# A fused embedding and attention kernel: the Performer stage written as straight code, with the next batch's work between this batch's products

## The edit

The loop over batches is written out four times. The norm is cut into `moment`, `variances` and `normed`: the moments of the next batch's tiles stand on VectorE between the key features and values of this batch, the variances behind them, and the normalized tiles between the query features. TensorE transposes the next batch's tiles between the contexts and the reads, makes its query columns ahead of the transposes of this batch's result and its key columns behind them, ahead of the projection; ScalarE's copies follow that order. The last batch does no norm for a following one.

```diff
@@ -752,7 +752,6 @@
 PAIR = 2 * DV
 KERNEL_EPS = 1e-3
 QK_SCALE = 1.0 / math.sqrt(math.sqrt(D))
-PERF_ITEMS = 4 + 4 + 2 * TB + TB + 12 + 2 + 2 * TB + TB
 
 
 class PerformerWeights:
@@ -796,20 +795,49 @@
 
             @block.vector
             def _(dve):
-                own = InOrder(dve, dve_own, NORM_STEPS + 2 * TB)
-                ring = Ring(dve, banks, filled, taken, PERF_ITEMS)
+                own = InOrder(dve, dve_own)
+                ring = Ring(dve, banks, filled, taken, 0)
                 dve.sem_inc(taken, len(banks))
-                norm_rows(nc, dve, own, z, lambda s: h[:, s, :], 0)
+
+                def row(b, s):
+                    return h[:, b * TB + s, :]
+
+                def moment(b, s):
+                    own.count(nc.vector.bn_stats(z.stats[:, s, :], row(b, s)))
+
+                def variances(b):
+                    own.wait()
+                    for s in range(TB):
+                        own.count(nc.vector.bn_aggr(z.mv[:, s, :], z.stats[:, s, :]))
+                    own.wait()
+                    own.step(nc.vector.tensor_scalar(z.rstd[:, :], z.mv[:, :, 1], EPS, None, ALU.add))
+                    nc.vector.reciprocal(z.rstd[:, :], z.rstd[:, :]).then_inc(z.var_ready, 1)
+
+                def normed(b, s):
+                    if s == 0:
+                        dve.wait_ge(z.rstd_ready, b + 1)
+                        if b >= 1:
+                            dve.wait_ge(z.psum_ready, b)
+                    nc.vector.tensor_scalar(z.xn[:, s, :], row(b, s), z.mv[:, s, 0:1], z.rstd[:, s:s + 1],
+                                            ALU.subtract, ALU.mult).then_inc(z.xn_ready, 1)
+
+                def columns(dst):
+                    for half in range(2):
+                        for c in range(2):
+                            src = ring.get()
+                            ring.take(nc.vector.tensor_scalar(dst[:, half, c * HALF:(c + 1) * HALF], bank[0:CH, src, 0:HALF],
+                                                              QK_SCALE, None, ALU.mult))
+
+                for s in range(TB):
+                    moment(0, s)
+                variances(0)
+                for s in range(TB):
+                    normed(0, s)
                 dve.wait_ge(set_up, 4)
-                with dve.Fori(0, B) as b:
-                    own.turn(b, NORM_STEPS)
-                    ring.turn(b)
-                    for i, dst in enumerate((qT, kT)):
-                        for half in range(2):
-                            for c in range(2):
-                                src = ring.get()
-                                ring.take(nc.vector.tensor_scalar(dst[:, half, c * HALF:(c + 1) * HALF], bank[0:CH, src, 0:HALF],
-                                                                  QK_SCALE, None, ALU.mult))
+                columns(qT)
+                columns(kT)
+                for b in range(B):
+                    ahead = b + 1 < B
                     for s in range(TB):
                         for half in range(2):
                             src = ring.get()
@@ -817,18 +845,23 @@
                                                               KERNEL_EPS, ALU.max, ALU.add))
                         src = ring.get()
                         ring.take(nc.vector.tensor_copy(v[:, s, 0:H * DV].rearrange("p (h c) -> p h c", h=H)[:, :, 0:D], bank[:, src, 0:C].rearrange("p (h d) -> p h d", h=H)))
+                        if ahead:
+                            moment(b + 1, s)
+                    if ahead:
+                        variances(b + 1)
                     for j in range(PAIRS):
                         for c in range(2):
                             src = ring.get()
                             ring.take(nc.vector.tensor_scalar(qpT[:, j, c * HALF:(c + 1) * HALF], bank[:, src, 0:HALF], 0.0, KERNEL_EPS,
                                                               ALU.max, ALU.add))
+                        if ahead and j >= 1:
+                            normed(b + 1, j - 1)
                     for part in range(2):
                         src = ring.get()
                         got = of_three(src)
                         dst = ctx[:, part * 3 * PAIR:(part + 1) * 3 * PAIR].rearrange("p (j c) -> p j c", j=3)
                         nc.vector.tensor_copy(dst[0:M, :, 0:DV], got[0:M, :, 0:DV])
                         ring.take(nc.vector.tensor_copy(dst[M:P, :, DV:], got[M:P, :, DV:PAIR]))
-                    norm_rows(nc, dve, own, z, lambda s: h[:, following(b) * TB + s, :], b + 1)
                     for s in range(TB):
                         for part in range(2):
                             src = ring.get()
@@ -838,45 +871,53 @@
                             ring.take(nc.vector.tensor_tensor(dst, got[:, :, :, 0:D], recip[:, :, :].unsqueeze(3).to_broadcast([P, 3, 2, D]),
                                                               ALU.mult))
                             ring.done()
+                    if ahead:
+                        columns(qT)
+                        columns(kT)
                     for s in range(TB):
                         src = ring.get()
-                        row = h[:, b * TB + s, :]
-                        ring.take(nc.vector.tensor_tensor(row, row, bank[:, src, 0:C], ALU.add))
-                    ring.done()
-                    ring.ended()
-                    own.ended()
+                        ring.take(nc.vector.tensor_tensor(row(b, s), row(b, s), bank[:, src, 0:C], ALU.add))
 
             @block.scalar
             def _(act):
                 root(nc, act, z, 0)
                 act.wait_ge(z.psum_ready, 1)
                 copy_transposed(nc, bank, z.xT, z.xT_ready)
-                with act.Fori(0, B) as b:
-                    root(nc, act, z, b + 1)
+                for b in range(B):
+                    if b + 1 < B:
+                        root(nc, act, z, b + 1)
+                        act.wait_ge(z.psum_ready, b + 2)
+                        copy_transposed(nc, bank, z.xT, z.xT_ready)
                     act.wait_ge(aT_psum, b + 1)
                     copy_transposed(nc, bank, aT, aT_ready)
-                    act.wait_ge(z.psum_ready, b + 2)
-                    copy_transposed(nc, bank, z.xT, z.xT_ready)
 
             @block.tensor
             def _(pe):
-                ring = Ring(pe, banks, filled, taken, PERF_ITEMS)
-                pe.wait_ge(z.xn_ready, TB)
-                transpose_rows(nc, pe, lambda s, k: z.xn[:, s, k * CH:(k + 1) * CH], ident, bank, z.psum_ready)
+                ring = Ring(pe, banks, filled, taken, 0)
+
+                def turn(b):
+                    pe.wait_ge(z.xn_ready, TB * (b + 1))
+                    transpose_rows(nc, pe, lambda s, k: z.xn[:, s, k * CH:(k + 1) * CH], ident, bank, z.psum_ready)
+
+                def columns(i):
+                    for half in range(2):
+                        for c in range(2):
+                            dst = ring.free()
+                            for k in range(2):
+                                at = i * C + half * CH
+                                ins = nc.tensor.matmul(bank[0:CH, dst, 0:HALF], w[rows_of(k), k, at:at + CH], z.xT[rows_of(k), k, c * HALF:(c + 1) * HALF],
+                                                       start=(k == 0), stop=(k == 1))
+                            ring.fill(ins)
+
+                turn(0)
                 pe.wait_ge(set_up, 4)
-                with pe.Fori(0, B) as b:
-                    ring.restart(b)
-                    pe.wait_ge(z.xT_ready, b * COPIES + COPIES)
-                    for i in range(2):
-                        for half in range(2):
-                            for c in range(2):
-                                dst = ring.free()
-                                for k in range(2):
-                                    at = i * C + half * CH
-                                    ins = nc.tensor.matmul(bank[0:CH, dst, 0:HALF], w[rows_of(k), k, at:at + CH], z.xT[rows_of(k), k, c * HALF:(c + 1) * HALF],
-                                                           start=(k == 0), stop=(k == 1))
-                                ring.fill(ins)
-                    ring.arrived(8)
+                pe.wait_ge(z.xT_ready, COPIES)
+                columns(0)
+                columns(1)
+                made = ring.n
+                for b in range(B):
+                    ahead = b + 1 < B
+                    ring.arrived(made)
                     for s in range(TB):
                         for half in range(2):
                             dst = ring.free()
@@ -886,15 +927,14 @@
                             ins = nc.tensor.matmul(bank[:, dst, 0:C], z.xT[rows_of(k), k, s * P:(s + 1) * P], w[rows_of(k), k, 2 * C:],
                                                    start=(k == 0), stop=(k == 1))
                         ring.fill(ins)
-
+                    made = ring.n
                     for j in range(PAIRS):
                         at = (j % 3) * P
```

(20 more changed lines are left out.)

## The program it belongs to

```python
h = h + _L0_attn_ref(_layernorm(h, axis=-1), w_qkv, b_qkv, w_proj, b_proj, projection)

def _L0_attn_ref(x, w_qkv, b_qkv, w_proj, b_proj, projection):
    qkv = x @ w_qkv.T + b_qkv                     # q, k, v: 12 heads of 16
    ...
    qp = relu(einsum('bhnd,md->bhnm', q * data_normalizer, projection)) + KERNEL_EPS
    kp = relu(einsum('bhnd,md->bhnm', k * data_normalizer, projection)) + KERNEL_EPS
    k_sum = kp.sum(axis=2)
    d_inv = 1.0 / einsum('bhnm,bhm->bhn', qp, k_sum)
    context = einsum('bhnm,bhnd->bhmd', kp, v)
    out = einsum('bhnm,bhmd->bhnd', qp, context) * d_inv[..., None]
    ...
    return out @ w_proj.T + b_proj
```

## The kernel as it stood

| what | value |
|---|---|
| time, median of 3 runs (lowest to highest) | 2328.84 us (2322.32 to 2333.43) |
| profiled execution: its time, its span | 2331.74 us, 2330.0 us |
| TensorE matmul, busy | 1777.5 us, 76% |
| VectorE, busy | 1274.7 us, 55% |
| ScalarE, busy | 883.9 us, 38% |
| mean granted clock of TensorE, whole run | 0.828 of full speed |
| Performer stage, 604 to 821 us: matmul, VectorE, ScalarE busy | 186.95, 115.06, 13.53 us of 217 |
| granted clock in that stage; in the 9.5 us before its first product | 0.96; 0.50 |

### Its profile

One profiled execution on the slowest core, in us unless ns is written; L12 is line 12 of the kernel. 1 busy time (PEld: TensorE's weight loads), 2 busy tenths in 40 slices (PEclk: granted clock), 3 DMA queues, 4 the chain that ended last, 5 costly groups with the idle time before them and its releaser, 6 DMA issues. The chain is left out here.

```text
span 2330.0 us, 49563 instructions
## 1 busy us (share of the span) xinstructions
PE 1777.5 (76%) x19286; PEld 1376.8 (59%) x19287; DVE 1274.7 (55%) x2702; ACT 883.9 (38%) x1819; POOL 406.1 (17%) x404
## 2 busy tenths in 40 slices
PE   8999956656788857999984099984884669962895
PEld 8999922312576634344444099973564569962794
DVE  6565559589455466777735022224886665543232
ACT  6555535254000033677762033324441224411341
POOL 0000005326000020000001612221000445503121
PEclk9999968879799978899995599997787555575898
DMA  5110000000000015112106211114110230024112
GB/s 173 35 31 19 1 13 0 0 1 0 1 0 0 0 33 130 26 44 49 38 4 249 68 45 51 51 40 107 17 29 6 68 69 0 2 70 189 43 50 91
DMA packets 115081, 107.30 MB, mean 46 GB/s; under 512 B 53091, under 2 KB 104352, under 8 KB 114338
## 3 DMA queue, kind: packets, MB, share of 16 engines
q1 hardware_dynamic: 107970, 92.18, 14.4%
q0 software_dynamic: 6720, 13.80, 1.8%
q10 hardware_dynamic: 288, 0.00, 0.0%
HBM read 78.78 MB, written 34.67 MB: 49 GB/s over the span
## 5 line engine op out<-in xcount | busy, mean ns | idle before, releaser
L374 PE MATMUL img_out<-img_w,img_feat 128*128 128x192 f32 x1728 | 284.8, 329 | 12.5 <-ACT img_feat L352 9.2
L374 PEld LDWEIGHTS img_out<-img_w,img_feat 128*128 128x128 f32 x1728 | 284.3, 192 | 12.4 <-ACT img_feat L352 8.8
L1271 DVE TENSOR_REDUCE att_peak<-att_bank 128x1 f32<-128x512 f32 x240 | 153.2, 683 | 40.1 <-PE att_bank L1378 38.7
L1325 ACT ACTIVATE att_probs<-att_bank 128x512 f32<-128x512 f32 x240 | 132.1, 611 | 71.2 <-PE att_bank L1390 71.0
L297 DVE SCALAR_TENSOR_TENSOR img_rest<-img_x,img_back,img_whole 128x1024 f32<-128x1024 f32 x60 | 77.0, 1283 | 119.9 <-ACT img_whole L339 119.9
L448 POOL TENSOR_TENSOR txt_read<-txt_state,txt_c_row 128x1536 f32<-128x1536 f32 x32 | 110.0, 3437 | 167.5 <-DVE txt_state L516 167.5
L1378 PE MATMUL att_bank<-values_k,values_q 96*128 96x512 bf16 x480 | 122.9, 321 | 9.4 <-DVEq L1264 6.4
L615 PE MATMUL txt_bank<-txt_read,all_ident 128*128 128x512 f32 x192 | 103.5, 681 | 32.5 <-POOL txt_read L448 32.4
L1390 PE MATMUL att_bank<-values_q,values_k 99*128 99x512 bf16 x480 | 114.3, 304 | 1.9 <-ACT att_probs L1325 1.0
L516 DVE TENSOR_TENSOR_SCAN txt_state<-txt_decay,txt_bank 128x1536 f32<-128x1536 f32 x32 | 107.3, 3352 | 1.1
L1876 PE MATMUL moe_slots_bank<-moe_w,moe_slots_hT 128*128 x576 | 101.8, 327 | 0.7 <-DVE moe_slots_y L1812 0.7
(11 more groups left out here) (431 smaller groups left out, 4015.2 us busy)
## 6 DMA issues: line engine op xcount, KB each, us to landing
moe_w<-in_moe_w SPq DMA_DIRECT2D x16, 576.0 KB
ffn_w<-in_ffn_w SPq DMA_DIRECT2D x16, 576.0 KB
qk_rows<-qk_parts SPq DMA_DIRECT2D x8, 720.0 KB, 6.2
values_q<-qk_rows SPq DMA_DIRECT2D x72, 80.0 KB, 2.8
values_k<-qk_rows SPq DMA_DIRECT2D x72, 80.0 KB, 3.1
img_x<-in_x SPq DMA_DIRECT2D x20, 256.0 KB, 2.9
moe_x_rows<-in_moe_blank SPq DMA_DIRECT2D x1, 4632.0 KB, 17.0
moe_slots_x<-moe_x_rows SPq DMA_DIRECT2D x48, 96.5 KB, 1.9
```

The costliest lines, as they stand in the source:

```text
L374: ins = nc.tensor.matmul(out[:, t, 0:C], feat[:, g % RING, part, t * P:(t + 1) * P], w[:, k, :], start=(k == 0), stop=(k == KTILES - 1))
L1271: ring.take(nc.vector.tensor_reduce(peak[:, j, s, 0:1], bank[:, slot, :], AX.X, ALU.max))
L1325: ring.take(nc.scalar.activation(probs[:, m % KEEP, j, 0:UNIT], bank[:, slot, :], ACT.Exp, scale=float(D) ** -0.5))
```

## A guess before measuring

The prediction took TensorE to bound the Performer stage: 18.5 us from waits in three transitions plus 2.4 us from the last batch, 20.9 us off 2328.8, with 0.6 us back, gives about 2308.5 us, range 2301 to 2317 us.

## On the chip

The kernel now needs 0.53% less time.

The changed kernel took 2315.66 us (median of 10 runs, 2307.09 to 2320.18) beside 2324.89 us of the kernel before (2320.0 to 2333.43, 10 runs). The two medians lie 9.2 us apart; the ratio of the two is put at 0.9947, 95% interval 0.9928 to 0.9965, which is about 12 us less. On a second chip it was 2311.38 us beside 2326.54 us, ratio 0.9952 (0.9923 to 0.998).

The account below looks back on a forecast made before the run.

Parts of the forecast that it names:

- The waits: Performer stage: independent matmuls of the next batch fill TensorE's six waits, 6.15 us in each of three transitions, 18.5 us together.
- The last batch: Performer stage, batch without follower: keeps its own waits, sheds unused norm (1.12) and unused transposes (1.29), 2.4 us.
- the norm between the query features: VectorE in the Performer stage: normalizing five tiles there (1.54 us) holds TensorE up by at most 0.2 us a batch.
- Later stages should only shift: Stages behind the Performer stand behind a barrier and should only shift; no change in their length was counted.
- the way to lose: Performer stage: mean clock 0.86, not 0.96, would add about 21 us, back to about 2329 us; chance of slower 0.03.

## Review

### Why the range held and the sum was wrong

The measured 2315.66 us lies in the forecast range of 2301 to 2317 us, near its slow end, and the direction was right. The forecast of 20 us less, to 2308.5 us, was the sum of one term that was too small and another that was missing. They have opposite signs, so the range held in part by luck: the stage that was changed gained more than was forecast, and two later stages gave half of it back.

**Main cause of the measured outcome.** The change shortened the Performer stage by 27 to 29 us (219.2 us from barrier to barrier before, 190.4 and 191.8 us in two traces of the changed kernel). Some 22.5 us of that came by giving TensorE the next batch's matmuls where it had waited. Then 9.3 to 9.6 us came back in the recurrent stage, which lies far behind and which the change does not touch: it went from 238.9 to 248.2 and 248.5 us, because its hardware loop of tiny matmuls then took 3.99 us a turn in place of 3.76. Written out four times, the Performer's code pushed that loop to another place in TensorE's instruction stream. With 63 idle semaphore increments put ahead of the loop, a turn took 3.76 us again, the stage 237.8 us, and the kernel 2302.11 us against 2311.38 us of the changed kernel on the same chip. With the same 63 behind the loop it stayed at 3.99 us.

**The waits.** Six waits of TensorE per batch, 6.15 us together, were to vanish in the three transitions from one batch to the next. They did, and TensorE had no idle time in those transitions. But a transition (start of one batch's key features to that of the next) went from 51.2 to 43.7 us, 7.5 us less and not 6.15. The mis-sized term is the price of a stop. The idle time in a row counts from the modelled end of the last matmul, and the next one starts ahead of that end when nothing holds it: after the change each group of matmuls starts about 0.16 us before the end of the group ahead (640.77 + 0.83 = 641.60, and the next group starts at 641.44). The reads of the contexts took 3.58 + 3.59 us in two pieces around a wait, and 6.84 us in one piece, 0.33 us less beside the wait itself. The Trainium skill says in Perfetto Trace Analysis, section Summary: the profiler window per engine type, that TensorE's reported end is an estimate; the overlap of 0.16 us agrees with it. Over six stops the difference is about 1.4 us a batch, 0.2 us a stop.

**A gain that was not in the sum.** In the third transition before, TensorE was granted half of its clock (0.50 from 757.2 to 763.8 us) and its transposes took 2.28 and 2.36 us in place of 1.30 and 1.29, which made that transition 53.7 us in place of 51.2. After the change no transition held such a stretch (1.00 from 625 to 784 us in both traces), so 2.5 us of the stage's gain are the clock. That the vanished waits kept the clock up is likely but not shown: the stretch stood behind waits like those of the transitions ahead of it, which ran at 1.00.

**Straight code.** With the loops over batches only written out and the order kept, a batch took 50.4 us, the stage 216.9 us and the kernel 2329.23 us (one run, beside 2328.14 us before). So nearly all of the gain is that of the order, and straight code is some 2.3 us of it.

**The last batch.** It was to shed 2.4 us, the norm ahead of its reads (1.12) and the unused transposes (1.29). In the first trace it shed about 3.4 us to the end of its projection: the wait ahead of the result's transposes also fell, from 1.45 to 0.65 us, as VectorE no longer had the norm to do ahead of the reads. In the second trace the projection ran partly at half clock (5.01 us in place of 3.53), and 1.5 us of that were lost again.

**VectorE.** The forecast charged at most 0.2 us a batch for the norm between the query features. It cost TensorE nothing: the query features take 6.46 us from their start to the contexts, before and after.

**Later stages should only shift.** This step failed. The recurrent stage gave back the 9.3 to 9.6 us above. The attention operands, right behind the Performer, went from 97.8 us at a granted clock of 0.83 to 100.2 us at 0.81 in one trace and 102.2 us at 0.78 in the other. A lower clock had been named as the way to lose, but for the Performer stage, where it stayed at 0.95 to 0.96. A denser stage ahead is not what brings it: with the order kept and only the loops written out, the operands took 101.5 us at 0.79, and every trace with the loops written out lies at 100.2 us or above, both traces that keep them at 97.8 us or below. How the written-out code does that stayed open. With the second trace, 27.4 - 9.3 - 4.4 leaves 13.7 us, and the ratio of 0.9947 (0.9928 to 0.9965) is 8 to 17 us of 2325. The two spans lie 22.3 us apart; the other 8.6 us fall in the stretches ahead of, between and behind these three stages, whose code did not change. The last of them alone took 292.7 us before, and 288.4 us in the kernel that differs from before only in the place of the recurrent loop.

**The clock as the way to the other side.** The forecast named a mean clock of 0.86 in the Performer stage as the way to end slower than before. It did not happen: with the recurrent loop moved back, the kernel stood at 0.9908 and 0.99 of before on two chips, 21 to 23 us less, close to the forecast.

**What stays open.** Which place in the instruction stream is slow, and why. The pause begins with the third turn of the loop, and the same steps written out behind the loop have none. The kernel before with its loop moved by 193 instructions, to the changed kernel's place counted within 256 instructions, had turns of 3.76 and 3.92 us by turns and a stage of 243.6 us, half of the loss. The Trainium skill, in Runtime: NRT & Kernel Launch, section Instruction fetch mechanics, says that code comes in blocks of 16 KiB and that a taken branch to a block which is not held makes the engine wait for a DMA of it. This case's trace agrees on the block (63 packets, 1.03 MB) but not on the cause. The queue of these packets, q8, is TensorE's: with 63 increments added on TensorE alone it went from 63 to 64 packets, and the other code queue, q14, stayed at 47. Between 1870 and 2010 us, most of the loop, the changed kernel's queues with traffic were

```profile
q1 hardware_dynamic: 65, 0.07, 0.2%
q14 instruction: 9, 0.07, 0.2%
```

and q8 is not among them, in some 35 turns with a pause. So a turn's 0.26 us is not a block of TensorE's code fetched by DMA.

### What to carry to other kernels

Where TensorE sets the pace and waits for what it has itself just made, put independent matmuls of the next tile there, and price a stop at its idle time plus some 0.2 us (7.5 us saved here where the idle times of six stops sum to 6.15). After a change that makes an engine's program longer, compare every later stage that holds a hardware loop of very short instructions, turn by turn, before the change is judged by the total. A few idle instructions, put where that engine waits anyway, tell whether the place of the code is at work, and here gave back 9 us of 2311.

### What the runs showed of the hardware that was not expected

- A hardware loop of 32x32 matmuls issued some 20 ns apart took 3.76 us a turn, 3.99 us, or 3.76 and 3.92 us by turns, with the same instructions and the same granted clock (0.50), as its code lay at one place or another. At 3.99 the pause of 0.26 us stood behind the first matmul of a turn, in each turn from the third on.
- 63 semaphore increments on TensorE stood 0.15 us apart (from 2022.7 to 2032.3 us) and lengthened the stage by 8.3 us where they stood on the path.
- The stage behind the Performer was granted 0.83 of the clock in the two traces of kernels that keep the loop over batches, and 0.78 to 0.81 in the six with it written out, with the same instructions.
